# An attention kernel whose output products move from one run of its pipeline into five

## The chip, the cores and the metric

The kernel runs on one core of a Trainium2 chip. The metric is the time of one execution on the device in microseconds (us), and the number for a kernel is the median of several executions. The core's engines are named as in the profile: PE is TensorE (matmuls, and PEld its loading of weights), DVE is VectorE, ACT is ScalarE, POOL is GpSimd, SP is SyncE, which here only issues transfers. Each engine executes its own list of instructions in order, and the engines wait for each other on semaphores.

## The reference

One attention layer with a residual, for 8 batches of N = 512 rows and D = 512 columns, 16 heads of 64, with one set of keys and values for all heads, all in float32. A small network over relative positions, once per launch, gives the bias. Cut to its core:

```python
xn = ln(x, g_norm)
q = (xn @ Wq).reshape(b, n, HEADS, DIM_HEAD).transpose(0, 2, 1, 3)
kv = xn @ Wkv
k, v = kv[..., :DIM_HEAD], kv[..., DIM_HEAD:]
# one null key and value is put ahead of k and v
q = l2norm(q) * q_scale
k = l2norm(k) * k_scale
sim = einsum('bhid,bjd->bhij', q, k) * SCALE + attn_bias   # causal, masked
attn = softmax(sim, axis=-1)
out = einsum('bhij,bjd->bhid', attn, v)
out = out.transpose(0, 2, 1, 3).reshape(b, n, HEADS * DIM_HEAD)
return x + ln(out @ Wout, g_out)
```

## The kernel before

Rows stand on the 128 partitions, so a batch has four tiles of rows, numbered t = 0 to 3. The 16 heads are worked on as eight pairs. Float32 accuracy on PE comes from splitting: each operand of a projection is a high and a low part (`xt_hi`, `xt_lo`, `wo_hi`, `wo_lo` and so on), and three products of parts are added up in one bank. A projection of a tile of queries (`q0` for heads 0 to 7, `q1` for heads 8 to 15) is 12 matmuls; the output product of a tile of rows, called `c` in the tables, is 8 pairs times 3, and one more for the null value, 25 matmuls.

The work is a software pipeline written by hand. Its unit is a run (b, p), batch b and pair p, and each engine has a function `run` that issues its part of it. `ORDER` lists the steps of a run for PE: 'qk' is the eight score tiles of the next pair (two matmuls each, into the banks `ps_s`), 'pt' the five groups of transposed probabilities of the present pair (into `ps_pt`, from where DVE or ACT copies them to `pts`), 'pv' its three values products (into `ps_o`, read at the end of the run), 'qt' the turned keys once a batch. At the places called 'fill' the table `FILL` puts, by pair, the work that is not of the heads: `xt` is a transposed tile of x for the next batch, `kv`, `nul`, `kvn`, `nn` its keys and values, `q0` and `q1` the projections, `pnt` the null probabilities, and `c` the output products of the batch before (offset -1). So all four `c` stand in run 0, which also does the first pair of the new batch. The other engines do what belongs to a filling place some steps later or earlier: `DVE_STAGES`, `ACT_STAGES` and `POOL_STAGES` give, for each piece of work, the distance in steps. A `c` has five operations after PE: DVE reads the statistics (L1146) and combines them (L1148), and then makes the first operation on the bank (L1150); POOL adds eps and takes a power (L875); DVE multiplies by that and adds the row of x, which lies in `res` (L1156). A score tile gets its bias and its row maximum on DVE (L1189), its exponential on ACT (L832); POOL multiplies by the reciprocal of the sum (L945).

All filling work goes through two banks, `ps_g0` and `ps_g1`, used in turn in the order of the table. `claim` waits until the former user of the bank has been read, `drained` until a piece of work has been read.

`iterations` writes out the first batch and the last one and has a loop in between, with the eight runs from (b, 1) to (b + 1, 0) as its body and six passes. The outputs of the pairs go to `ot_hi` (ACT) and `ot_lo` (DVE), with one place for each of the eight pairs; since run 0 writes the place of pair 0 while it also issues the products that read the batch before, ACT waits there for all four `c`:

```python
                        if p == 0:
                            wait(act, c_ps, at(b, T, 0))
                        act.activation(ot_hi[:, p, :], ps_o[:], ACT.Copy).then_inc(oh_made, 1)
```

SP issues the transfers of a run in the order written in its `run`: the bias tile (`load_bias`, L454) and the transposing transfer of queries (`turn_q`) of two runs later, and in run 0 also the rows of x for the residual and the four stores of the output. Tiles of x for the next batch come in runs 1 and 3.

Of the kernel before, what the change touches and what calls it, by code (L numbers as in the profile page):

```python
# [91 lines left out]

DN_AT, PN_AT, DEN_AT, RR_AT, NORM_AT = [5, 10], [5, 17], [5, 15], [9, 18], [9, 19]

QA_AT, QB_AT = 13, 14
# [1174 lines left out]
```

## Time and profile before

| | |
|---|---|
| median of 3 executions | 1206.92 us (1205.5 to 1211.3) |
| the profiled execution | 1211.66 us |
| its span in the trace | 1209.9 us |
| mean granted clock of PE | 0.928 of full speed |
| busy share of the span | PE 83%, DVE 66%, POOL 53%, ACT 49% |

Times in the rows are from the start of the span, which is 1.8 us shorter than the time of that execution. Busy shares are averages over the whole; the runs of a batch differ much, and so the trace is cut run by run, at the end of the values product, which is the last thing that PE does in a run.

### The profile page before, as it was taken

To read this page: it belongs to the slowest core of one execution; us is meant where nothing else is said; L and a number is where in the kernel's file an instruction comes from. 1 tells how busy PE (TensorE), PEld (TensorE's weight loads), DVE (VectorE), ACT (ScalarE), POOL (GpSimd) and SP (SyncE) were. 2 spreads that over 40 slices of the span, in tenths; PEclk is the share of its full clock that TensorE was granted. 3 is DMA by queue.
4 is the path that set the end of the run, shared out by engine and by line. 5 is a ranking of instruction groups with operands and counts; after the bars stand their busy time and mean duration, and the time that the engine had idled before them with its cause. 6 is when DMAs were issued, how large, how long until landed. Compare 5 with 4: busy or idle time off the path is not lost.

```text
span 1209.9 us, 21419 instructions
## 1 busy us (share of the span) xinstructions
PE 1008.2 (83%) x5472; PEld 677.9 (56%) x5472; DVE 798.8 (66%) x2118; ACT 598.7 (49%) x1657; POOL 646.8 (53%) x1255
## 2 busy tenths in 40 slices
PE   0665879899888979898888978898897979899778
PEld 0342446576565746575465755566565755567446
DVE  7644586856676576765767576766767576776763
ACT  4242565644555255543556255553557255553670
POOL 5222575745575374644556364754657364754760
PEclk9877899999898988899799989899799998999999
DMA  5103222222313232123313132132222223132311
GB/s 178 44 18 88 70 70 53 53 71 86 80 44 80 72 95 53 46 69 96 79 27 93 47 98 51 44 96 79 70 53 57 83 71 78 44 87 70 79 44 53
DMA packets 104369, 83.72 MB, mean 69 GB/s; under 512 B 72248, under 2 KB 72768, under 8 KB 104272
## 3 DMA queue, kind: packets, MB, share of 16 engines
q1 hardware_dynamic: 104272, 82.78, 26.3%
q14 instruction: 79, 0.65, 0.2%
q8 instruction: 18, 0.29, 0.1%
HBM read 57.56 MB, written 8.43 MB: 55 GB/s over the span
## 4 chain that ended last, share of the span: by engine, by line
PE 47%; POOL 16%; issue 15%; DVE 13%; ACT 6%; DMA 2%; DVEq 1%; ACTq 0%; POOLq 0%; SPq 0%
PE ps_g L666 12%; PE ps_o L644 10%; PE ps_g L565 10%; POOL pr L945 8%; PE ps_pt L629 5%; POOL rq L875 4%; PE ps_s L619 3%; DVE qss L1122 2%; PE ps_s L620 2%; DVE pr L1189 2%; PE ps_g L559 2%; ACT pr L832 2%; ACT qsq L799 2%; DVE pts L1232 1%; DVE qf L1132 1%
## 5 line engine op out<-in xcount | busy, mean ns | idle before, releaser
L832 ACT ACTIVATE pr<-pr,mn 128x512 f32<-128x512 f32 (+3 forms) x512 | 283.7, 555 | 280.2 <-DVE mn L1189 279.5
L945 POOL TENSOR_TENSOR pr<-pr,rr 128x128 f32<-128x128 f32 (+3 forms) x512 | 362.8, 739 | 0.0
L1189 DVE CUSTOM_DVE_ANT_0 pr<-ps_s,tb,nsn 128x512 f32<-128x512 f32 (+3 forms) x512 | 266.5, 545 | 106.5 <-PE ps_s L620 99.4
L629 PE MATMUL ps_pt<-ident,pr 128*128 128x128 f32 x1280 | 206.7, 288 | 88.7 <-DVE pts L1232 61.2
L629 PEld LDWEIGHTS ps_pt<-ident,pr 128*128 128x128 f32 x1280 | 153.7, 148 | 119.0 <-issue 73.1
L644 PE MATMUL ps_o<-pts,v 128*64 128x512 f32 (+3 forms) x1024 | 188.3, 509 | 0.0
L619 PE MATMUL ps_s<-ka,qa 128*128 128x512 f16 (+3 forms) x512 | 156.9, 306 | 26.4 <-DVE mn L1189 20.4
L875 POOL TENSOR_TENSOR rq<-qssg,half 128x8 f32<-128x8 f32 x64 | 106.8, 1669 | 127.3 <-DVE qssg L1125 127.3
L855 ACT ACTIVATE pts<-ps_pt 128x512 f32<-128x512 f32 x192 | 112.0, 583 | 119.2 <-PE ps_o L644 117.4
L620 PE MATMUL ps_s<-kb,qb 65*128 65x512 f16 (+3 forms) x512 | 154.9, 304 | 0.0
L644 PEld LDWEIGHTS ps_o<-pts,v 128*64 128x64 f32 x1024 | 72.2, 156 | 100.9 <-issue 95.4
L565 PE MATMUL ps_g<-wq_hi,xt_hi 128*128 128x512 f32 x256 | 111.0, 434 | 0.2 <-ACT xs L773 0.2
L619 PEld LDWEIGHTS ps_s<-ka,qa 128*128 128x128 f16 x512 | 49.8, 97 | 104.1 <-DVE mn L1189 47.2
L935 POOL TENSOR_TENSOR den<-rs,pn 128x4 f32<-128x4 f32 x128 | 27.9, 218 | 138.1 <-ACT pn L849 137.8
L565 PE MATMUL ps_g<-wq_lo,xt_hi 128*128 128x512 f32 x256 | 101.4, 396 | 0.0
L666 PE MATMUL ps_g<-wo_hi,ot_hi 128*128 128x512 f32 x256 | 101.3, 396 | 0.0
L666 PE MATMUL ps_g<-wo_lo,ot_hi 128*128 128x512 f32 x256 | 101.3, 396 | 0.0
L666 PE MATMUL ps_g<-wo_hi,ot_lo 128*128 128x512 f32 x256 | 101.3, 396 | 0.0
L565 PE MATMUL ps_g<-wq_hi,xt_lo 128*128 128x512 f32 x256 | 101.3, 396 | 0.0
L832 ACT ACTIVATION_READ_ACCUMULATOR pr<-pr,mn 128x1 f32 x512 | 96.1, 188 | 0.0
L1232 DVE COPY pts<-ps_pt 128x512 f32<-128x512 f32 x128 | 86.7, 677 | 1.9 <-PE ps_pt L629 1.8
L1122 DVE TENSOR_REDUCE qss<-qsq 128x8 f32<-128x512 f32 x64 | 43.8, 685 | 60.8 <-ACT qsq L799 60.0
(143 smaller groups left out, 1499.6 us busy)
## 6 DMA issues: line engine op xcount, KB each, us to landing
tb<-bias_rows SPq DMA_DIRECT2D x64, 512.0 KB, 4.0
xs<-x SPq DMA_DIRECT2D x32, 256.0 KB, 3.9
res<-x SPq DMA_DIRECT2D x32, 256.0 KB, 2.9
out<-res SPq DMA_DIRECT2D x32, 256.0 KB, 2.0
pts<-L_cond_Wq SPq DMA_DIRECT2D x4, 512.0 KB, 5.7
pts<-L_cond_Wout SPq DMA_DIRECT2D x4, 512.0 KB, 3.6
qn<-L_cond_w SPq DMA_DIRECT2D x1, 1024.0 KB, 11.0
qa<-qn SPq DMA_TRANSPOSE x64, 4.5
```

The lines of the kernel that those rows point to most:

```text
L565: mm = pe.matmul(bank, lhs, rhs, start=i == 0, stop=i == len(pairs) - 1)
L619: pe.matmul(o, qa[p % 2][:, h, rows], ka[:, N - S_N[t]:], start=True, stop=False)
L620: pe.matmul(o, qb[p % 2][:, h, rows], kb[0:DH + 1, N - S_N[t]:], start=False, stop=True).then_inc(qk_ps, 1)
L629: mm = pe.transpose(ps_pt[n % 2][:, col + (t - kb_) * P:col + (t - kb_ + 1) * P], pr[:, slot(p, h), at_:at_ + P], ident[:])
L644: mm = pe.matmul(ps_o[h * DH:(h + 1) * DH, kb_ * P:N], v[:, T - 1 - kb_, :], pts[:, (GROUPS * p + g) % PSLOTS, col:col + w], start=kb_ == ...
L666: mm = pe.matmul(bank[:], o[:, q, rows], w[:, q, :], start=False, stop=q == PAIRS - 1 and o is ot_lo)
L832: act.activation(e, e, ACT.Exp, bias=mn[:, s, t:t + 1], scale=-1.0, accum_out=rs[:, s, t:t + 1]).then_inc(exp_done, 1)
L855: act.activation(pts[:, n % PSLOTS, :], ps_pt[n % 2][:], ACT.Copy).then_inc(pt_drained[n % 2], 1)
L875: pool.tensor_tensor(dst, src, half[:, 0:width], ALU.pow).then_inc(ready, 1)
L945: m = pool.tensor_tensor(e, e, rr[:, s, t:t + 1].broadcast_to([P, S_N[t]]), ALU.mult)
L1189: dve.tensor_tensor_reduce(pr[:, s, S_AT[t]:S_AT[t] + S_N[t]], ps_s[i % SBANKS][:, 0:S_N[t]], tb[p % 2][:, h, 0:S_N[t]], 1.0, nsn[:, t, 2 ...
L1232: dve.tensor_copy(pts[:, n % PSLOTS, :], ps_pt[n % 2][:]).then_inc(pt_drained[n % 2], 1)
```

## The change

The four output products of a batch are spread over runs 0 to 3 of the next one, in halves: `c` is the first half, `c+` the second, and likewise for the projections, though only `c0`, `c2`, `c3`, `kv` and `nul` and one projection really have something between their halves. A run has four filling places instead of three, and the order of steps in it is slightly other: the first value product goes ahead of the last group of transposes. The projection `q0` of tile 3 moves from run 6 to run 5. So that runs 0 to 3 can write their outputs while the products still read those of the batch before, `ot_hi` and `ot_lo` have four places more, and batches use the places of pairs 0 to 3 in turn (`place_of`). Since the places depend on whether the batch is odd, the loop body has two batches: three passes of 16 runs. SP stores the outputs of tile 0 to 3 in runs 0, 2, 3 and 4, each behind that run's bias and queries, and loads rows of x in between. After the last batch, runs 0 to 4 stand once more with the products alone.

Beside this, the second layer of the bias network starts one run earlier in the lead-in and has buffers of its own (`zbn6`, `zmv`, `zve`, `zrstd`) in place of those of the rows, a small buffer on POOL is doubled (`nsq`), and the launch sets `dynamic_dma_scratch_size=1024`. The number of matmuls stays the same.

```diff
...
+SPARE = 4
...
-ORDER = [('qk', 0), ('qk', 1), ('fill', 0), ('qk', 2), ('pt', 0), ('qk', 3), ('pt', 1), ('qk', 4),
-         ('fill', 1), ('qk', 5), ('pt', 2), ('qk', 6), ('pt', 3), ('qk', 7), ('qt', 0), ('fill', 2),
-         ('pt', 4), ('pv', 0), ('pv', 1), ('pv', 2)]
+ORDER = [('qk', 0), ('qk', 1), ('fill', 0), ('pt', 0), ('qk', 2), ('qk', 3), ('pt', 1), ('qk', 4),
+         ('fill', 1), ('qk', 5), ('pt', 2), ('qk', 6), ('fill', 2), ('qk', 7), ('pt', 3), ('qt', 0),
+         ('fill', 3), ('pv', 0), ('pt', 4), ('pv', 1), ('pv', 2)]
 STEPS = len(ORDER)
+FILLS = 4
 TILE_OF = [(0, 3), (0, 2), (0, 1), (0, 0), (1, 3), (1, 2), (1, 1), (1, 0)]
 
 
 FILL = {
-    0: [[('c', 0, -1)], [('c', 1, -1)], [('c', 2, -1), ('c', 3, -1)]],
-    1: [[('q1', 1, 0)], [('q1', 2, 0)], []],
-    2: [[('q1', 3, 0)], [], [('xt', 0, 1)]],
-    3: [[('xt', 1, 1)], [], [('xt', 2, 1), ('xt', 3, 1)]],
-    4: [[('nul', 0, 1), ('kv', 0, 1), ('nn', 0, 1)], [('q0', 0, 1)], [('kvn', 0, 1)]],
-    5: [[('q0', 1, 1)], [('q0', 2, 1)], []],
-    6: [[('q0', 3, 1)], [], []],
-    7: [[], [('pnt', 0, 0)], [('q1', 0, 1)]],
+    0: [[], [('c', 0, -1)], [], [('c+', 0, -1)]],
+    1: [[('q1', 1, 0), ('q1+', 1, 0)], [('q1', 2, 0), ('q1+', 2, 0)], [('c', 1, -1), ('c+', 1, -1)], []],
+    2: [[('q1', 3, 0), ('q1+', 3, 0)], [('c', 2, -1)], [('c+', 2, -1)], [('xt', 0, 1)]],
+    3: [[('xt', 1, 1)], [('c', 3, -1)], [('c+', 3, -1)], [('xt', 2, 1), ('xt', 3, 1)]],
+    4: [[('nul', 0, 1), ('kv', 0, 1), ('nul+', 0, 1), ('kv+', 0, 1), ('nn', 0, 1)], [('q0', 0, 1), ('q0+', 0, 1)], [], [('kvn', 0, 1)]],
+    5: [[('q0', 1, 1), ('q0+', 1, 1)], [('q0', 2, 1), ('q0+', 2, 1)], [], [('q0', 3, 1), ('q0+', 3, 1)]],
+    6: [[], [], [], []],
+    7: [[], [('pnt', 0, 0)], [('q1', 0, 1)], [('q1+', 0, 1)]],
 }
...
-    ('xt', 2): [-12, -7, 2], ('xt', 3): [-12, -6, 2], ('c', 0): [1, 2], ('c', 1): [1, 2], ('c', 2): [0, 3],
-    ('c', 3): [3, 4],
...
+    ('c+', 0): [1, 2],
+    ('c+', 1): [2, 4],
+    ('c+', 2): [1, 3],
+    ('c+', 3): [1, 3],
...
-PTS_AT = [3, 6, 10, 10, 14]
-OH_AT, OL_AT = 19, 19
...
+PTS_AT = [3, 6, 10, 10, 15]
...
+OH_AT = 19
+OL_AT = 20
+X_IN_RUN = {3: (3,), 2: (2,)}
...
+STORE_RUN = (0, 2, 3, 4)
+LAST_RUN = STORE_RUN[T - 1]
...
+NET, KV_WEIGHTS = (3, 4, 5), 4
...
-
-    def batch(b):
+    def batch(b, odd):
         for p in range(1, PAIRS):
-            run(b, p)
-
-    for p in range(1, PAIRS):
-        run(-1, p)
-    run(0, 0)
-    batch(0)
-    run(1, 0)
-    with eng.Fori(1, B - 1) as b:
-        batch(b)
-        run(b + 1, 0)
-    batch(B - 1)
-    run(B, 0)
+            run(b, p, odd)
+
+    batch(-1, 1)
+    run(0, 0, 0)
+    batch(0, 0)
+    run(1, 0, 1)
+    with eng.Fori(0, B // 2 - 1) as i:
+        b = i * 2 + 1
+        batch(b, 1)
+        run(b + 1, 0, 0)
+        batch(b + 1, 0)
+        run(b + 2, 0, 1)
+    batch(B - 1, (B - 1) % 2)
+    for p in range(LAST_RUN + 1):
+        run(B, p, B % 2)
...
+def place_of(p, odd):
+
+
+    return PAIRS + p if odd and p < SPARE else p
...
+            def store(b, t):
+                sp.wait_ge(weights, 1)
+                drained(sp, b, "c", t)
+                sp.dma_start(out[bass.ds(b, 1), t * P:(t + 1) * P, :].rearrange("a p d -> (a p) d"), res[t % 2][:]
+                             ).then_inc(out_sent[t % 2], 16)
...
-                if p == 0 and exists(b - 1):
-                    store(b - 1)
+                for t in range(T):
+                    if p == (0 if t < 2 else STORE_RUN[t - 2] + 1) and exists(b - 1):
+                        load_rows(b - 1, t)
                 if p == 1 and exists(b + 1) and not is_lead_in(b):
 
                     load_x(b + 1, (0, 1))
                     sp.wait_ge(weights, 1)
                     sp.wait_ge(kv_ready, at(b, 1, 1))
                     sp.dma_start(mask_u8[DH:DH + 1, :], mask[bass.ds(b + 1, 1), :]).then_inc(mask_in, 16)
-                if p == 3 and exists(b + 1):
-                    load_x(b + 1, (2, 3))
+                if p in X_IN_RUN and exists(b + 1):
+                    load_x(b + 1, X_IN_RUN[p])
+                for t in range(T):
+                    if p == STORE_RUN[t] and exists(b - 1):
+                        store(b - 1, t)
...
-            def project_out(b, t):
-                bank = claim(pe, b, "c", t)
+            def project_out(b, t, part, odd):
                 rows = slice(t * P, (t + 1) * P)
-                if t == 0:
-                    pe.wait_ge(o_drained, at(b, PAIRS, PAIRS - 1))
-                    drained(pe, b, "pnt", 0)
-                pe.matmul(bank[:], pnt[:, rows], nvw[:], start=True, stop=False)
-                for q in range(PAIRS):
-                    if t == 0 and q == PAIRS - 1:
-                        pe.wait_ge(o_drained, at(b, PAIRS, PAIRS))
+                if part == 0:
+                    claim(pe, b, "c", t)
+                    if t == 0:
+                        pe.wait_ge(o_drained, at(b, PAIRS, PAIRS // 2))
+                bank, _ = bank_of(b, "c", t)
+                for q in range(part * PAIRS // 2, (part + 1) * PAIRS // 2):
+                    if t == 0 and q >= PAIRS // 2:
+                        pe.wait_ge(o_drained, at(b, PAIRS, q + 1))
                     for o, w in ((ot_hi, wo_hi), (ot_hi, wo_lo), (ot_lo, wo_hi)):
-                        mm = pe.matmul(bank[:], o[:, q, rows], w[:, q, :], start=False, stop=q == PAIRS - 1 and o is ot_lo)
-                mm.then_inc(c_ps, 1)
-
-            def fill(name, i, b):
+                        pe.matmul(bank[:], o[:, place_of(q, odd), rows], w[:, q, :], start=q == 0 and w is wo_hi and o is ot_hi, stop=False)
+                if part:
+                    if t == 0:
+                        drained(pe, b, "pnt", 0)
+                    pe.matmul(bank[:], pnt[:, rows], nvw[:], start=False, stop=True).then_inc(c_ps, 1)
...
```

The rows of the stage tables that matter here are shown (a distance in steps from the filling place); the others move by a step or two in the same way.

On PE, at the end of run 3 of the loop, before (L619 and L620 are a score tile, L559 the transposed tiles of x, 2 and 3):

```order
L619 MATMUL ps_s1<-ka,qa0 128x128
L620 MATMUL ps_s1<-kb,qb0 128x128
L557 REGISTER_ALU
L559 MATMUL ps_g1<-ident,xs 128x128 x4
L171 REGISTER_ALU
L557 REGISTER_ALU
L559 MATMUL ps_g0<-ident,xs 128x128 x4
```

and at the same place in the changed kernel (L753 is the last matmul of product `c` of tile 3, L702 and L703 the score tile, L712 a group of transposed probabilities, L633 the tiles of x):

```order
L753 MATMUL ps_g0<-nvw,pnt 128x512
L232 REGISTER_ALU
L702 MATMUL ps_s1<-ka,qa0 128x128
L703 MATMUL ps_s1<-kb,qb0 128x128
L232 REGISTER_ALU
L712 MATMUL ps_pt0<-ident,pr 128x128 x4
L232 REGISTER_ALU
L631 REGISTER_ALU
L633 MATMUL ps_g1<-ident,xs 128x128 x4
L232 REGISTER_ALU
L631 REGISTER_ALU
L633 MATMUL ps_g0<-ident,xs 128x128 x4
```

A product now fills ps_g0 shortly ahead of the tile of x that takes the same bank.

On DVE at the end of the same run 3, before (L1189 is the bias, L1226 a copy of turned queries, L1075 reads a tile of x from its bank):

```order
L1189 ISA pr,mn<-ps_s1,tb0,nsn 128x128
L1189 ISA mn 128x1
L1226 COPY qb1<-qa1 64x1024
L1075 TENSOR_TENSOR xt_lo<-ps_g1,xt_hi 128x4x128
L1075 TENSOR_TENSOR xt_lo<-ps_g0,xt_hi 128x4x128
L1195 REGISTER_ALU
L1196 RECIPROCAL rr<-den 128x4
```

and after (L1278 is the bias, L1235 to L1245 the work of product `c` of tile 3, L1164 the tile of x):

```order
L1278 ISA pr,mn<-ps_s1,tb0,nsn 128x128
L1278 ISA mn 128x1
L1234 REGISTER_ALU
L1235 BN_STATS cbn6<-ps_g0 128x6
L1237 BN_AGGR cmv<-cbn6 128x2
L1239 SCALAR_TENSOR_TENSOR ps_g0<-ps_g0,cmv,gout_row 128x512
L1245 SCALAR_TENSOR_TENSOR res1<-ps_g0,crs,res1 128x512
L1317 COPY qb1<-qa1 64x1024
L1164 TENSOR_TENSOR xt_lo<-ps_g1,xt_hi 128x4x128
L1164 TENSOR_TENSOR xt_lo<-ps_g0,xt_hi 128x4x128
L1284 REGISTER_ALU
L1285 RECIPROCAL rr<-den 128x4
```

The four operations on the product stand behind the run's last bias and ahead of the turned queries, the tiles of x and the reciprocal.

On SP, in run 0 of the loop before (L454 is a bias tile, L463 the transposing transfer, L481 the rows of x for the residual, L472 the stores):

```order
L454 DMA tb<-bias_rows 128x2x512
L463 DMA_TRANSPOSE qa<-qn 128x8x128
L171 REGISTER_ALU
L481 ISA
L481 DMA res<-x 128x512
L481 ISA
L481 DMA res<-x 128x512
L379 ISA
L472 DMA out<-res 128x512
```

and after, in run 2 and the start of run 3 (L528 is the bias tile, L537 the transposing transfer, L475 a tile of x for the next batch, L543 the store):

```order
L528 DMA tb<-bias_rows 128x2x512
L535 REGISTER_ALU
L537 DMA_TRANSPOSE qa<-qn 128x8x128
L232 REGISTER_ALU
L475 ISA
L475 DMA xs<-x 128x512
L445 ISA
L543 ISA
L543 DMA out<-res 128x512
L232 REGISTER_ALU
L528 DMA tb<-bias_rows 128x2x512
L537 DMA_TRANSPOSE qa<-qn 128x8x128
```

A store and a load of x now stand between the bias loads of neighbouring runs; before, four stores stood together at the end of run 0.

## Rows read from the trace of the kernel before

**Rows 1.** The page: span, and busy time of each engine.

```profile
span 1209.9 us, 21419 instructions
...
PE 1008.2 (83%) x5472; PEld 677.9 (56%) x5472; DVE 798.8 (66%) x2118; ACT 598.7 (49%) x1657; POOL 646.8 (53%) x1255
```

**Rows 2.** Stretches, runs 0 to 7: length; PE, PEld, DVE, ACT, POOL; clock; DMA.

```profile
663.30:693.56 30.26, 30.25 (x152) 23.11 (x152) 16.33 (x40) 7.89 (x23) 10.76 (x25) 1.00 0.21 64
693.56:710.00 16.44, 12.95 (x77) 8.95 (x78) 10.94 (x30) 9.07 (x25) 9.63 (x17) 1.00 0.45 110
710.00:726.60 16.60, 13.15 (x69) 8.04 (x70) 12.59 (x33) 8.79 (x26) 11.96 (x26) 0.79 0.32 78
726.60:740.79 14.19, 11.26 (x66) 6.20 (x66) 11.63 (x33) 8.70 (x25) 8.10 (x18) 0.88 0.38 90
740.79:758.36 17.57, 16.48 (x99) 12.04 (x99) 8.98 (x29) 9.54 (x26) 7.75 (x14) 1.00 0.11 29
758.36:776.27 17.91, 15.22 (x77) 9.92 (x78) 14.90 (x41) 9.43 (x28) 14.22 (x28) 0.83 0.22 54
776.27:789.73 13.46, 11.13 (x72) 7.05 (x72) 10.19 (x28) 8.36 (x24) 8.17 (x16) 0.98 0.18 37
789.73:801.51 11.78, 10.63 (x70) 7.08 (x70) 8.38 (x27) 8.59 (x25) 7.15 (x16) 1.00 0.45 104
```

**Rows 3.** The chain that ended last, 655 to 800: start, length, what.

```profile
664.40 5.60 PE ps_g L666 x24
...
670.23 0.44 PE ps_pt L629 x4
...
749.45 2.81 PE ps_g L565 x12
```

**Rows 4.** PE in order of time: values products ending runs 0 to 3, last batch.

```profile
1104.27 2.43 PE L644 MATMUL ps_o<-pts,v 128*64 128x512 f32 x16
...
1118.40 2.58 PE L644 MATMUL ps_o<-pts,v 128*64 128x512 f32 x16
...
1132.24 3.84 PE L644 MATMUL ps_o<-pts,v 128*64 128x512 f32 x16
...
1142.81 2.58 PE L644 MATMUL ps_o<-pts,v 128*64 128x512 f32 x16
```

**Rows 5.** DVE, end of run 0: first entry into the loop, and a turn.

```profile
282.18 0.74 DVE L1156 SCALAR_TENSOR_TENSOR res<-ps_g,crs,res 128x512 f32<-128x512 f32 x1
282.84 0.74 DVE L1189 CUSTOM_DVE_ANT_0 pr<-ps_s,tb,nsn 128x512 f32<-128x512 f32 x1
...
694.84 0.74 DVE L1156 SCALAR_TENSOR_TENSOR res<-ps_g,crs,res 128x512 f32<-128x512 f32 x1
697.89 0.75 DVE L1189 CUSTOM_DVE_ANT_0 pr<-ps_s,tb,nsn 128x512 f32<-128x512 f32 x1 [2.31 <-PE ps_s L620]
```

**Rows 6.** PE in order of time, end of run 5.

```profile
770.71 1.09 PE L629 MATMUL ps_pt<-ident,pr 128*128 128x128 f32 x4 [2.69 <-DVE pts L1232]
771.73 4.54 PE L644 MATMUL ps_o<-pts,v 128*64 128x512 f32 x16
```

**Rows 7.** Groups by line: busy us, mean ns of one, idle before.

```profile
L945 POOL TENSOR_TENSOR pr<-pr,rr 128x128 f32<-128x128 f32 (+3 forms) x512 | 362.8, 739 | 0.0
...
L1150 DVE SCALAR_TENSOR_TENSOR ps_g<-ps_g,cmv,gout_row 128x512 f32<-128x512 f32 x32 | 24.3, 759 | 1.1
L1156 DVE SCALAR_TENSOR_TENSOR res<-ps_g,crs,res 128x512 f32<-128x512 f32 x32 | 23.9, 745 | 2.8 <-POOL crs L875 2.8
L1146 DVE BATCH_NORM_STATS2 cbn<-ps_g 128x6 f32<-128x512 f32 x32 | 22.3, 697 | 50.3 <-PE ps_g L666 50.3
...
L875 POOL TENSOR_TENSOR crs<-cve,half 128x1 f32<-128x1 f32 x32 | 17.7, 553 | 2.5
```

**Rows 8.** DVE in order of time, lead-in.

```profile
49.79 0.69 DVE L1065 BATCH_NORM_STATS2 bn<-xs 128x6 f32<-128x512 f32 x1 [1.51 <-DMA xs<-x]
```

**Rows 9.** Waits of SP's queue: sum, count, longest.

```profile
SPq L454 <- DVE mn L1189: 391.9, 42, 17.3
```

More of the change, by code:

```diff
@@ L71 @@
-    7: [[], [('pnt', 0, 0)], [('q1', 0, 1)]],
[8 rows of a table added]
 }
 DVE_STAGES = {
[5 rows of a table removed]
+    ('kvn', 0): [1, 6],
+    ('nn', 0): [2],
+    ('pnt', 0): [3],
+    ('q0+', 0): [0, 8, 11],
+    ('q0+', 1): [1, 5, 10],
+    ('q0+', 2): [-1, 5, 7],
+    ('q0+', 3): [-1, 5, 7],
+    ('q1+', 0): [-3, 6, 10],
+    ('q1+', 1): [1, 6, 10],
+    ('q1+', 2): [1, 6, 9],
+    ('q1+', 3): [3, 5, 7],
+    ('xt', 0): [-13, -7, 3],
+    ('xt', 1): [-8, -5, 4],
+    ('xt', 2): [-13, -8, 2],
+    ('xt', 3): [-12, -7, 2],
+    ('c+', 0): [1, 2],
@@ L95 @@
-QA_AT, QB_AT = 13, 14
-PTS_AT = [3, 6, 10, 10, 14]
-OH_AT, OL_AT = 19, 19
-PT_BY_DVE = (1, 2)
+    ('kvn', 0): [1],
+    ('xt', 0): [-8],
+    ('xt', 1): [-8],
+    ('xt', 2): [-16],
+    ('xt', 3): [-8],
+    ('c+', 0): [0],
+    ('c+', 1): [0],
+    ('c+', 2): [1],
+    ('c+', 3): [1],
+    ('q0+', 0): [1, 7],
+    ('q0+', 1): [1, 6],
+    ('q0+', 2): [1, 7],
+    ('q0+', 3): [2, 5],
+    ('q1+', 0): [2, 3],
+    ('q1+', 1): [2, 3],
+    ('q1+', 2): [0, 7],
+    ('q1+', 3): [-1, 4],
+}
+DN_AT = [5, 10]
@@ L132, in stages @@
 def stages(lags, b, p, step):
-    for d in (-1, 0, 1):
-        for k in range(3):
+    for d in (-2, -1, 0, 1):
+        for k in range(FILLS):
             for name, i, batch in fillers(b, p + d, k):
@@ L181, in general_uses @@
                     for name, i, batch in fillers(b, p, k):
-                        uses[batch, name, i] = len(uses)
+                        if not name.endswith("+"):
+                            uses[batch, name, i] = len(uses)
                 elif what == "qt" and pair(b, p + 2)[1] == 0:
@@ L379, in drained, with rows_turned @@
             eng.wait_ge(g_drained[bank], before + 1)
+        def rows_turned(eng, b):
+            last = {}
+            for t in range(T):
+                last[g_use(2, "xt", t)[0]] = t
+            for t in last.values():
+                drained(eng, b, "xt", t)
         def claim(eng, b, name, i):
@@ L488, in run @@
                     load_weights(KC + 2)
+                if is_lead_in(b) and p == NET[2]:
                     store_table()
@@ L599, in turn_k, with project_q @@
                 mm.then_inc(kt_ps, 1)
-            def project_q(b, c, t):
-                bank = claim(pe, b, f"q{c}", t)
-                if c == 0 and t == 0:
-                    for i in range(T):
-                        drained(pe, b, "xt", i)
+            def project_q(b, c, t, part):
+                if part == 0:
+                    claim(pe, b, f"q{c}", t)
+                    if c == 0 and t == 0:
+                        rows_turned(pe, b)
+                bank, _ = bank_of(b, f"q{c}", t)
                 rows, cols = slice(t * P, (t + 1) * P), slice(c * HC * DH, (c + 1) * HC * DH)
-                products(bank[:], [(xt[:, k, rows], w[:, k, cols]) for k in range(KC)
-                                   for xt, w in ((xt_hi, wq_hi), (xt_hi, wq_lo), (xt_lo, wq_hi))]).then_inc(q_ps, 1)
+                a = products(bank[:], [(xt[:, k, rows], w[:, k, cols]) for k in range(KC)
+                                       for xt, w in ((xt_hi, wq_hi), (xt_hi, wq_lo), (xt_lo, wq_hi))], part)
+                if part:
+                    a.then_inc(q_ps, 1)
             def scores(b, p, i):
@@ L684, in fill, with run @@
                 else:
-                    project_out(b, i)
-            def run(b, p):
+                    project_out(b, i, part, odd)
+            def run(b, p, odd):
                 fb, fp = pair(b, p + 1)
-                if is_lead_in(b) and p == 4:
-                    pe.wait_ge(stage_read, KC + 1)
-                if is_lead_in(b) and p == 5:
+                if is_lead_in(b) and p == NET[2]:
                     network(1)
@@ L946, in normalise, with run @@
                 m.then_inc(normed, 1)
-            def run(b, p):
+            def run(b, p, odd):
                 fb, fp = pair(b, p + 1)
-                if is_lead_in(b) and p == 4:
+                if is_lead_in(b) and p == NET[0]:
                     rstd_of_network(1)
```

130 lines of the change are left out of this document (80 added, 50 removed), and 9 rows, old and new, of tables (ACT_STAGES, DVE_STAGES, POOL_STAGES).

## The prediction

> **What bounds the kernel now.** I read the page first, then the ends of the runs on TensorE (PE), then the busy time run by run, and last the rows around single waits. The page says that PE is busy 83% of the span [rows 1], which hides how unlike the eight runs of a batch are. Cut at the last matmul of each run's values product (PE ps_o L644), one batch reads 30.26, 16.44, 16.60, 14.19, 17.57, 17.91, 13.46 and 11.78 us for runs 0 to 7, 138.2 us together [rows 2]. In run 0 PE is busy for 30.25 of 30.26 us at granted clock 1.00, while ScalarE (ACT) works 7.9 us of it and VectorE (DVE) 16.3: the four output products stand there back to back. 24 of their matmuls take 5.60 us [rows 3], so a product of 25 takes 5.83, four 23.3, and what is left, 30.26 - 23.3 = 6.9 us, is the work that every run has on PE (scores, turned weights, values product). In runs 2, 3 and 5 the granted clock is 0.79 to 0.88, and each of these runs is far longer than its work: run 3 has 6.9 us and three transposed tiles of x at 0.44 [rows 3], 8.2 us, and takes 14.19. Runs with none of the extra work, in the last batch, take 9.3 us (1136.08 to 1145.39, [rows 4]): that is the loop of PE, DVE, ACT and POOL that no run goes below. So the kernel is PE-bound in run 0 and partly in run 4, and bound by chains through DVE and POOL elsewhere.
>
> One more wait repeats. After each turn of the loop DVE starts the first bias of run 1 at 697.89, 2.31 us idle, though its operand is long there; at the first entry into the loop, where no branch is taken, the same instruction follows at once (282.18, 282.84) [rows 5]. Run 1 takes 16.44 us behind a turn [rows 2] and 14.28 without one (1106.70 to 1120.98, [rows 4]): 2.2 us a turn. Six passes have five turns.
>
> **The products move.** Run 0 keeps one product and loses three. At PE's pace it has 6.9 + 5.83 = 12.8 us; PE will wait in its first steps for the biases that DVE still owes to the run before, about 1.2 us, so 14.0: a gain of 16.3 us a batch.
>
> Run 1 gets c1. PE has 6.9 + 2 x 2.8 (a projection is 12 matmuls in 2.81 us, [rows 3]) + 5.83 = 18.4 us. DVE has 10.9 us there now [rows 2] and gets 2.4 (three operations of 0.70 to 0.76, [rows 7], and the aggregate), so it is not the bound. 18.6 against 14.28: a loss of 4.3.
>
> Run 2 gets c2 in two halves. PE has 6.9 + 2.8 + 0.44 + 5.83 = 16.0; now it takes 16.60 at clock 0.79, with PE waiting for DVE. DVE would have 12.6 + 2.4 = 15.0. The halves stand just where PE waits now, ahead of the second head's transposes. I take 16.6, no change.
>
> Run 3 gets c3. PE has 8.2 + 5.83 = 14.1, DVE 11.6 + 2.4 = 14.0. But the order shows that the last transposed tile of x goes to ps_g0, the bank that c3 has just filled. Until DVE has read c3's statistics and made two operations on it, 0.697 + 0.759 + 0.745 = 2.2 us [rows 7] in series behind the last bias, PE stands before that transpose with all three values products queued behind it. From c3's end PE has only 1.0 us to do (a score, two groups of transposes). And DVE comes late: behind c2 it has those 2.2 us and eight more operations of the same class, about 6.5 us, where PE has 3.9 to the run's end, so it enters run 3 some 2.7 us late. PE loses 1.5 us waiting for the first biases and 3 before the bank: 14.1 + 4.4 = 18.5, a loss of 4.3 a batch. Between the bounds (14.1, all hidden; 20.0, the product simply added to 14.19) I choose nearer to the upper one because of this bank.
>
> **The last projection moves** from run 6 to the fourth filling place of run 5. There PE waits now 2.69 us for DVE's copy and then runs at half pace (16 matmuls in 4.54 us, [rows 6], 2.43 in other runs, [rows 4]). The projection's 2.8 us go into that wait. DVE gets 0.86 us more at its end, which the next run's start absorbs. Run 5 stays at 17.9 (bounds 15.3, its PE work, and 20.7). Run 6 has 13.46 - 2.8 at best and 9.3 at least, still with the projection's last two DVE operations and the turned keys: 11.2, a gain of 2.3. Runs 4 and 7 keep their work.
>
> **The halves** add no matmul. Each half has its own start on the accumulating bank; nothing reads between them. The second set of places for the pair outputs (four more) removes the need that all products end before run 0's output is written; it costs nothing but memory. The pow on POOL (0.553, [rows 7]) moves with each c into runs 1 to 3, ahead of a head's four multiplications (4 x 0.739 = 3.0): 0.75 us with its addition. The multiplications are wanted only in the next run's third group of transposes, some 8 us in; without that cover it would cost 0.75 x 3 a batch.
>
> **The loop** has 16 runs a pass instead of 8: three passes, two turns instead of five. Three turns at 2.2 us are 6.6; behind the remaining two, c1 makes run 1 PE-bound and part of the stall may hide (up to 4.4 more). I take 7. Two pages weigh in here. The Trainium skill, Advanced Engine Details and Errata (Control Flow Timing), gives about 108 ns for a compare-and-branch; by it the saving would be 0.3 us. The Trainium skill, Runtime: NRT & Kernel Launch (Instruction fetch mechanics), says that a taken branch whose target is not in the prefetch window stalls for a fetch. By that the trace agrees, with 2.31 us, and the larger saving stands; no run here shows the fetch itself.
>
> **The queue of SP.** Loads and stores of a batch's rows are spread over runs 0 to 4. A store that waits for c0 now stands ahead of run 1's bias load and transposing transfer, and the load of x tile 2 waits for PE at the end of run 2, ahead of run 3's. These feed a run later; SP waits 391.9 us in all before the bias loads [rows 9], since they are issued as soon as buffers free. Cost nothing; up to 2 us a batch if one lands late.
>
> **Lead-in.** The network's second layer goes ahead of the last two tiles of x on DVE, whose idle there is 1.51 us for a transfer [rows 8] and about as much again; and the last projection comes earlier in front of the first transposing transfer. Gain 2 us (0 to 5).
>
> **The sum.** A batch: +4.3 + 0 + 4.3 + 0 - 2.3 - 16.3 = -10.0 us, 7 times = -70. The last batch has empty runs under c2 and c3 (15.1 and 9.3 us, [rows 4]), which PE's work lifts by 1.5 and about 5: 2 us less gain. -68 - 7 - 2 = -77. The profiled execution took 1211.7 us, 4.7 above the median of the three runs: 1135 for it, 1130 for the median.
>
> **Rivals.** (1) The chains give way: waits vanish as PE always has a product at hand, and runs come to their PE work (12.8, 18.4, 16.0, about 15, 17.6, 16.5, 10.5, 11.8 = 118.6, 17 less than 136): 7 x 17 + 9 = 128 less, about 1080. For it speaks run 0, which has no idle now; against it the bank of run 3 and DVE's in-order queue. (2) Half of each moved product is not covered: runs 1 to 3 and 5 at 19, 19.5, 19, 19: 5 worse a batch than forecast, 1165. (3) The change does not do what it says: each product is added whole to runs 1 to 3 (20.1, 22.4, 20.0) and the projection to run 5 (20.7). That gives 137 a batch, no gain but the turns: about 1205. Against it speak PE's waits in exactly these runs. (4) Slower: DVE's queue. Each c stands in it ahead of the reciprocal of the second head, whose POOL multiplications (3.0 us) PE wants in the next run. If a run's DVE tail exceeds the 8 us that the next run's first products cover, every following run starts late by the rest, and the delay is passed on through runs 1 to 4. It decides from 10 us a batch beyond the forecast, 2.5 in each of the four: at 3.5 each the batch is 4 longer than now, 1230. The tail worked out above is 6.5 + 3, with one wait; it is near, so it keeps a chance. (A loop body twice as long could also cost fetch time all along; the straight code of the first batch shows none.)
>
> **Chances.** Forecast 0.58 (1105 to 1150), rival 1 0.18, rival 2 0.14, rival 3 0.04, rival 4 0.06. What a measurement here can tell from no change is about 0.5%, 6 us. Faster 0.90, same 0.04, slower 0.06. The range goes from 1083, within rival 1, to 1172, beyond rival 2; the forecast's own is 1105 to 1150.
>
> **What would show it.** In the profile after: run 0 near 14 us, run 1 near 18.6 and PE without idle in it; in run 3 a wait of PE before its last transposed tile of x for DVE's second operation on an output; run 6 near 11; a stall of DVE behind every second batch only; clock nearer 1.00 in runs 1 to 3. The prediction is wrong if run 2 or 3 exceeds 20 us, if run 5 grows by the whole projection, or if run 0 stays above 16.

## The result, and the profile after

| | before | after |
|---|---|---|
| median | 1206.51 us | 1151.62 us (1148.46 to 1153.84, 4 runs) |
| ratio | 1 | 0.9536, interval 0.9499 to 0.9572 |
| profiled execution | 1211.66 us | 1148.46 us |
| span | 1209.9 us | 1146.7 us |
| mean granted clock of PE | 0.928 | 0.966 |

The change saves 55 us by the medians, where 77 were forecast; 1151.6 lies inside the range (1083 to 1172) and 1.6 beyond the forecast's own (1105 to 1150). Of the 22 us between forecast and median, 8 are spread: the profiled execution of before was the longest of its runs, that of after the shortest, so on the profiled executions 63 us were saved and the miss is 13.5. The rest of the text is about these.

From the page of after come the span, the busy time of the engines, and the queues that bring instructions (transfers, MB, share of the DMA engines' span):

```profile
span 1146.7 us, 21438 instructions
...
PE 971.7 (85%) x5472; PEld 651.6 (57%) x5472; DVE 783.2 (68%) x2118; ACT 597.5 (52%) x1657; POOL 655.9 (57%) x1255
...
q8 instruction: 52, 0.85, 0.3%
q14 instruction: 80, 0.66, 0.2%
```

PE does the same 5472 matmuls in 36.5 us less busy time [rows 1], at a higher mean clock. One batch of the loop cut as in [rows 2], run by run from 0 to 7 (length; PE, PEld, DVE, ACT, POOL; clock; DMA):

```profile
633.36:647.39 14.03, 13.01 (x79) 8.88 (x79) 9.60 (x27) 7.45 (x23) 8.52 (x19) 1.00 0.23 58
647.39:665.84 18.45, 18.45 (x103) 13.38 (x101) 12.34 (x33) 9.14 (x26) 11.24 (x21) 1.00 0.45 129
665.84:682.76 16.92, 16.16 (x93) 11.61 (x93) 13.50 (x36) 8.41 (x24) 11.85 (x24) 1.00 0.15 46
682.76:702.13 19.37, 14.91 (x90) 10.12 (x91) 14.48 (x40) 9.31 (x26) 9.68 (x22) 1.00 0.55 139
702.13:719.87 17.74, 16.55 (x98) 11.91 (x99) 8.87 (x29) 9.69 (x26) 7.93 (x14) 1.00 0.08 18
719.87:736.33 16.46, 15.90 (x88) 10.92 (x88) 15.35 (x39) 10.05 (x29) 13.23 (x25) 1.00 0.24 63
736.33:748.30 11.97, 9.77 (x62) 5.80 (x62) 10.09 (x31) 7.94 (x23) 9.55 (x21) 0.86 0.25 64
748.30:759.79 11.49, 10.76 (x69) 6.63 (x70) 8.05 (x25) 8.46 (x25) 6.92 (x15) 1.00 0.33 73
```

This batch takes 126.4 us; the forecast was 126.2 without a turn. Runs 0, 1, 2, 4 and 7 are within 0.4 us of their terms (14.0, 18.6, 16.6, 17.6, 11.8). That the sum fits as closely is in part luck: runs 3 and 6 are 0.9 and 0.8 us longer than forecast, run 5 is 1.4 shorter. Run 1 has no idle on PE, and the clock of runs 2, 3 and 5 is 1.00, where it was 0.79 to 0.88.

Other batches are longer, in two places. The first is run 1 behind a turn of the loop: 25.48 and 23.98 us in the two batches that follow one, 18.4 in the other four of the loop. PE in order of time (start, us, what, idle before it and what ended that), at each of the two turns, and then the first stretch behind the first turn in the columns of the windows:

```profile
512.12 1.52 PE L727 MATMUL ps_o<-pts,v 128*64 128x384 f32 x12
517.05 0.61 PE L702 MATMUL ps_s<-ka,qa 128*128 128x512 f16 x1 [3.41 <-issue]
517.45 0.63 PE L703 MATMUL ps_s<-kb,qb 65*128 65x512 f16 x1
...
772.33 1.51 PE L727 MATMUL ps_o<-pts,v 128*64 128x384 f32 x12
777.00 0.39 PE L702 MATMUL ps_s<-ka,qa 128*128 128x512 f16 x1 [3.15 <-issue]
```

```profile
513.64:523.20 9.56, 6.15 (x17) 4.41 (x17) 2.71 (x7) 0.60 (x1) 3.31 (x6) 0.64 0.80 130
```

Here PE itself stands, 3.41 and 3.15 us, and waits for nothing that the profile shows. Before, PE went through the turn with at most 0.2 us and only DVE stood [rows 5]. Behind the first of the two the granted clock is 0.64: score tiles take 0.61 instead of 0.39 us. The second is run 3, between 19.32 and 21.60 us, 20.1 in the mean.

### The profile page after: what moved, and what is told of

Same layout as the page of the kernel before. It is cut to its first block, busy times and chain, and to the rows that moved or that the text cites. A ratio compares the mean times of both kernels' runs of the same rounds, so it can differ in the third digit from the quotient of the medians.

```text
span 1146.7 us, 21438 instructions
## 1 busy us (share of the span) xinstructions
PE 971.7 (85%) x5472; PEld 651.6 (57%) x5472; DVE 783.2 (68%) x2118; ACT 597.5 (52%) x1657; POOL 655.9 (57%) x1255
## 4 chain that ended last, share of the span: by engine, by line
PE 53%; issue 15%; DVE 14%; POOL 12%; ACT 4%; DVEq 1%; DMA 1%; POOLq 0%; SPq 0%; ACTq 0%
PE ps_g L749 13%; PE ps_g L641 13%; PE ps_o L727 8%; PE ps_pt L712 7%; POOL pr L1034 5%; PE ps_s L702 4%; PE ps_s L703 3%; DVE pr L1278 2%; DVE qss L1211 2%; POOL rq L963 2%; ACT pr L920 1%; DVE qf L1221 1%; POOL crs L963 1%; PE ps_g L633 1%; DVE cbn L1235 1%
## 5 line engine op out<-in xcount | busy, mean ns | idle before, releaser
L1034 POOL TENSOR_TENSOR pr<-pr,rr 128x128 f32<-128x128 f32 (+3 forms) x512 | 368.6, 750 | 0.0
L1278 DVE CUSTOM_DVE_ANT_0 pr<-ps_s,tb,nsn 128x512 f32<-128x512 f32 (+3 forms) x512 | 267.4, 544 | 92.2 <-PE ps_s L703 83.8
L712 PE MATMUL ps_pt<-ident,pr 128*128 128x128 f32 x1280 | 202.0, 282 | 7.1 <-ACT pts L943 5.3
L702 PE MATMUL ps_s<-ka,qa 128*128 128x512 f16 (+3 forms) x512 | 155.2, 308 | 61.0 <-DVE mn L1278 33.7
L727 PE MATMUL ps_o<-pts,v 128*64 128x512 f32 (+3 forms) x1024 | 173.6, 457 | 20.3 <-DVE pts L1323 8.8
L712 PEld LDWEIGHTS ps_pt<-ident,pr 128*128 128x128 f32 x1280 | 145.5, 143 | 79.4 <-issue 49.9
L703 PE MATMUL ps_s<-kb,qb 65*128 65x512 f16 (+3 forms) x512 | 151.1, 306 | 0.0
L702 PEld LDWEIGHTS ps_s<-ka,qa 128*128 128x128 f16 x512 | 50.4, 99 | 139.4 <-issue 65.1
L749 PE MATMUL ps_g<-wo_hi,ot_hi 128*128 128x512 f32 x256 | 106.3, 415 | 0.0
L727 PEld LDWEIGHTS ps_o<-pts,v 128*64 128x64 f32 x1024 | 59.5, 138 | 73.0 <-issue 54.3
## 6 DMA issues: line engine op xcount, KB each, us to landing
qn<-L_cond_w SPq DMA_DIRECT2D x1, 1024.0 KB, 10.7
```

Source lines behind the costliest of these rows:

```text
L702: pe.matmul(o, qa[p % 2][:, h, rows], ka[:, N - S_N[t]:], start=True, stop=False)
L703: pe.matmul(o, qb[p % 2][:, h, rows], kb[0:DH + 1, N - S_N[t]:], start=False, stop=True).then_inc(qk_ps, 1)
L712: mm = pe.transpose(ps_pt[n % 2][:, col + (t - kb_) * P:col + (t - kb_ + 1) * P], pr[:, slot(p, h), at_:at_ + P], ident[:])
L727: mm = pe.matmul(ps_o[h * DH:(h + 1) * DH, kb_ * P:N], v[:, T - 1 - kb_, :], pts[:, (GROUPS * p + g) % PSLOTS, col:col + w], start=kb_ == ...
L749: pe.matmul(bank[:], o[:, place_of(q, odd), rows], w[:, q, :], start=q == 0 and w is wo_hi and o is ot_hi, stop=False)
L1034: m = pool.tensor_tensor(e, e, rr[:, s, t:t + 1].broadcast_to([P, S_N[t]]), ALU.mult)
```

## The experiments

Each ratio is to the kernel before, run on the same chip in the same hour; the ratio of the changed kernel is 0.9536.

**The loop.** Three kernels separate the length of the loop's body from the products. In the first the changed kernel is written out:

```diff
-    with eng.Fori(0, B // 2 - 1) as i:
-        b = i * 2 + 1
+    for b in range(1, B - 1, 2):
         batch(b, 1)
         run(b + 1, 0, 0)
         batch(b + 1, 0)
         run(b + 2, 0, 1)
```

> The changed kernel with its loop written out, batch by batch, nothing else. Theory F (fetch): with a loop body of two batches PE waits for its own code at each of the two turns (3.41 and 3.15 us idle there, and the run behind is 7.0 and 5.5 us longer than in batches without a turn), so straight code takes 12.5 us off: about 1139, and run 1 is 18.4 in every batch. Rival S: the long run 1 of every second batch has another cause (SP's transfers that start there), or straight code costs fetch time all along: 1150 or more, with long runs 1 in the same batches.

1134.65 us, ratio 0.9376 (0.9329 to 0.9423). Run 1 takes 18.37 us in all seven batches that have the product, and where the turn stood PE goes on at once:

```profile
511.50 1.51 PE L726 MATMUL ps_o<-pts,v 128*64 128x384 f32 x12
512.95 0.39 PE L701 MATMUL ps_s<-ka,qa 128*128 128x512 f16 x1
```

Theory F holds, rival S falls. The trace of the changed kernel also shows transfers of instructions in the pauses: in the window from 513 to 518 us, in which PE stands, the instruction queue q8 moved one of its transfers, and two in that of the second pause. Written out, the kernel has none from 512 to 518 us, where the first turn stood.

```profile
q8 instruction: 1, 0.02, 1.4%
```

The profiled execution is 10.7 us shorter than that of the loop (1137.77), the medians 17; the 12.5 expected lie between the two. In the trace run 1 gives back 13 us and run 3 takes 3.5 of them, where the clock falls behind its wait in five batches of six instead of two.

In the second the kernel before gets a body of two batches, its products untouched:

```diff
-    with eng.Fori(1, B - 1) as b:
+    with eng.Fori(0, B // 2 - 1) as i:
+        b = i * 2 + 1
         batch(b)
         run(b + 1, 0)
+        batch(b + 1)
+        run(b + 2, 0)
```

> The kernel before with a loop body of two batches and three passes, products where they were. Theory F: PE's code no longer stays at hand from pass to pass; its instruction queue moves data throughout the loop and PE itself idles about 3 us at each of two turns, where it had 0.2 before. 11 us of five turns against 6 to 14 of two: 1201 to 1210. Rival T, the forecast's count (a turn costs 2.2 us however long the body is): three turns less, 1200, and no new wait of PE.

1214.98 us, ratio 1.0051 (1.0027 to 1.0074): slower by half a per cent. The page and PE at the two turns:

```profile
q8 instruction: 50, 0.82, 0.3%
q14 instruction: 80, 0.66, 0.2%
```

```profile
551.55 1.95 PE L647 MATMUL ps_o<-pts,v 128*64 128x512 f32 x14
556.82 0.56 PE L622 MATMUL ps_s<-ka,qa 128*128 128x512 f16 x1 [3.32 <-issue]
...
829.00 2.43 PE L647 MATMUL ps_o<-pts,v 128*64 128x512 f32 x16
835.17 0.39 PE L622 MATMUL ps_s<-ka,qa 128*128 128x512 f16 x1 [3.74 <-issue]
```

The longer body alone brings PE's stall and the transfers of q8, 50 against 18 in the kernel before, which had one of them while its loop turned. The same two views of the kernel before, PE at its first turn:

```profile
q8 instruction: 18, 0.29, 0.1%
```

```profile
416.73 0.39 PE L619 MATMUL ps_s<-ka,qa 128*128 128x512 f16 x1 [0.19 <-issue]
```

But the turns are not what makes this kernel slower. By the length of run 1, against 14.4 us without a turn, the two turns cost 5.0 and 3.8 us, 8.8 together. In the kernel before, run 1 takes 16.4 to 16.7 us behind three of the five turns and 18.0 behind the other two, where the clock falls, one of which reads

```profile
555.19:573.19 18.00, 14.43 (x78) 9.53 (x78) 11.09 (x30) 9.15 (x26) 11.03 (x20) 0.91 0.50 118
```

so that five turns cost 14.2 us over the 14.29 without one. Two long turns for five short ones thus save some 5 us here. What costs more is run 7, which is 1.2 to 1.9 us longer in each of the six batches, 8.5 together, with a turn or without: DVE waits 1.5 to 1.7 us there for the transposing transfer, and PE for DVE.

```profile
789.30 0.42 DVE L1229 COPY qb<-qa 64x1024 f16<-64x1024 f16 x1 [1.50 <-DMA qa<-qn]
```

That is why the kernel is slower than theory F's 1201 to 1210 too. Why the transfer lands later is open; the changed kernel does not have this wait, its run 7 takes 11.5 us in all six. So theory F holds for PE's pause and not for the time, and the ratio of this run does not price a turn.

In the third the kernel before is written out in the same way:

> The kernel before with its loop written out. If the five turns cost 2.2 us each, as its run 1 shows (16.5 behind a turn, 14.3 without), 11 us less: 1196. If straight code has to be fetched at a cost, 1207 or more.

1199.97 us, ratio 0.9928 (0.9905 to 0.9952): 8.7 us less (6 to 11), and run 1 takes 14.28 to 14.29 us in every batch. So by the times a turn costs 1.2 to 2.3 us with the short body, and by the length of run 1 from 2.2 us, as read from [rows 5], to 3.7 where the clock falls behind it. With the long body of the changed kernel run 1 is 5.5 and 7 us longer.

**The products.** Back to run 0, with rows and stores of the output beside them:

```diff
-    0: [[], [('c', 0, -1)], [], [('c+', 0, -1)]],
+    0: [[('c', 0, -1), ('c+', 0, -1)], [('c', 1, -1), ('c+', 1, -1)], [], [('c', 2, -1), ('c+', 2, -1), ('c', 3, -1), ('c+', 3, -1)]],
...
```

> The changed kernel with all four products back in run 0 of the next batch (and the rows of x and the stores of the output together there, as before); loop, steps, halves of projections and the projection in run 5 stay. By the run lengths measured with and without products the batch gains 16.2 in run 0 and loses 4.1, 0.7 and 5.2 in runs 1 to 3: without the spreading it is 6.2 longer, seven times 43, so about 1195. Rival: the new order of steps and the projection carry much of the gain, and the products alone matter little: below 1180.

1214.67 us, ratio 1.0032 (1.0009 to 1.0056). The spreading carries the whole gain, and the rest of the change, its gains and losses together, brings nothing. It is 60 us and not 43, because the runs that lose a product do not fall back to their old lengths: run 1 behind run 0 here (the columns of the windows),

```profile
659.19:689.13 29.94, 29.94 (x153) 23.07 (x154) 16.22 (x38) 8.23 (x23) 10.42 (x23) 1.00 0.21 63
689.13:706.23 17.10, 14.60 (x77) 9.27 (x78) 11.95 (x32) 9.37 (x26) 11.49 (x21) 0.90 0.46 138
```

takes 17.1 us, and not the 14.3 of a run without product, at a clock of 0.90 and with a wait of 1.97 before its values product. Without c1 PE has gaps in it.

In one piece instead of halves:

```diff
-    2: [[('q1', 3, 0), ('q1+', 3, 0)], [('c', 2, -1)], [('c+', 2, -1)], [('xt', 0, 1)]],
-    3: [[('xt', 1, 1)], [('c', 3, -1)], [('c+', 3, -1)], [('xt', 2, 1), ('xt', 3, 1)]],
+    2: [[('q1', 3, 0), ('q1+', 3, 0)], [], [('c', 2, -1), ('c+', 2, -1)], [('xt', 0, 1)]],
+    3: [[('xt', 1, 1)], [], [('c', 3, -1), ('c+', 3, -1)], [('xt', 2, 1), ('xt', 3, 1)]],
```

> The changed kernel with the products of tiles 2 and 3 each in one piece at the third place of their run, instead of halves at the second and third. Forecast: halves cost and bring nothing but the place where PE works, 1152. Rival: half a product at the second place covers PE's wait for DVE, and without it 1 to 2.8 us of each of runs 2 and 3 come back, 14 to 39 in all: 1165 to 1190, with a lower clock in these runs.

1164.98 us, ratio 0.9624 (0.9600 to 0.9648). The medians are 13 us apart. Run 2 stays (16.83 against 16.92), run 3 is 3.2 us longer in the batch shown above (3.4 in the mean of six, in a trace of the longest of the four executions):

```profile
692.69:715.27 22.58, 16.72 (x90) 10.54 (x91) 15.05 (x41) 9.31 (x26) 9.86 (x22) 0.92 0.42 115
```

The rival is right for run 3 and the forecast for run 2: PE waits 2.1 us for biases there instead of 0.6, and the clock is 0.92.

**Run 3.** What the forecast said of its bank shows in the batch with the longest run 3. PE at the transposed tiles of x, then the same place three batches later, and DVE ahead of the first:

```profile
432.66 0.60 PE L633 MATMUL ps_g<-ident,xs 128*128 128x128 f32 x4
436.37 0.65 PE L633 MATMUL ps_g<-ident,xs 128*128 128x128 f32 x4 [3.11 <-DVE res L1245]
...
830.54 1.11 PE L633 MATMUL ps_g<-ident,xs 128*128 128x128 f32 x4 [2.48 <-DVE res L1245]
```

```profile
433.40 0.70 DVE L1235 BATCH_NORM_STATS2 cbn<-ps_g 128x6 f32<-128x512 f32 x1
434.25 0.18 DVE L1237 BATCH_NORM_AGGREGATE cmv<-cbn 128x2 f32<-128x6 f32 x1
434.46 0.76 DVE L1239 SCALAR_TENSOR_TENSOR ps_g<-ps_g,cmv,gout_row 128x512 f32<-128x512 f32 x1
435.49 0.75 DVE L1245 SCALAR_TENSOR_TENSOR res<-ps_g,crs,res 128x512 f32<-128x512 f32 x1 [0.27 <-POOL crs L963]
```

PE waits until DVE's second operation is over, 2.48 to 3.11 us, in six batches of six. Behind some of these waits the matmuls run at half pace (1.11 us for four transposes instead of 0.65). Three kernels try to shorten the wait. Product 3 earlier:

```diff
-    3: [[('xt', 1, 1)], [('c', 3, -1)], [('c+', 3, -1)], [('xt', 2, 1), ('xt', 3, 1)]],
+    3: [[('xt', 1, 1), ('c', 3, -1)], [('c+', 3, -1)], [], [('xt', 2, 1), ('xt', 3, 1)]],
```

> The changed kernel with the product of tile 3 one filling place earlier in run 3 (its halves at the first and second place, the third empty). Theory bank: PE's wait of 3.11 us before the last transposed tile of x, for DVE's second operation on that product, goes, run 3 falls from 19.4 to about 16.4, seven times: 1131. Rival DVE: DVE is busy for 14.5 of the 19.4 us there and sets the run anyway; the wait moves elsewhere in the run and no more than 1 us a batch is won: 1145 to 1152.

1159.73 us, ratio 0.9598 (0.9554 to 0.9642): not faster. The theory fails in this form, since the wait does not go. PE, and DVE ahead of it:

```profile
697.63 1.11 PE L633 MATMUL ps_g<-ident,xs 128*128 128x128 f32 x4 [3.13 <-DVE res L1245]
```

```profile
694.63 0.76 DVE L1239 SCALAR_TENSOR_TENSOR ps_g<-ps_g,cmv,gout_row 128x512 f32<-128x512 f32 x1
695.30 0.54 DVE L1159 TENSOR_SCALAR xs<-xs,mv,rstd 128x512 f32<-128x512 f32 x1
695.75 0.69 DVE L1323 COPY pts<-ps_pt 128x512 f32<-128x512 f32 x1
...
696.75 0.75 DVE L1245 SCALAR_TENSOR_TENSOR res<-ps_g,crs,res 128x512 f32<-128x512 f32 x1
```

The last matmul of the product starts 1.6 us sooner into the run (10.1 us after its start, where it was 11.7), but the second operation keeps its place in DVE's list, now behind three others, and PE arrives earlier at the same wait. It is 3.13 or 3.14 us in all six batches, and behind four of them the clock falls. So product 3 alone is not the lever; DVE's list and the operations in series are. The next two take one of these each. ACT makes DVE's two copies in run 3:

```diff
+def by_dve(p):
+    return () if p == 3 else PT_BY_DVE
```

> The changed kernel with the two copies of transposed probabilities that DVE makes in a run (0.69 us each) made by ACT in run 3 alone. Theory DVE queue: DVE comes to product 3 late because it is busy without a gap from the start of the run, and the wait before the last tile of x shortens by what is taken from its list, 1.4 us: seven batches 10, and up to 2 more in batches where the clock fell behind that wait: 1140. Theory bank alone (the wait is set by the two operations behind the product whatever stands ahead): no change.

1148.37 us, ratio 0.9483 (0.9464 to 0.9502), which does not part clearly from the changed kernel. The wait at the place shown above becomes 2.48 us, 0.63 less, and it is 2.48 to 2.52 in all six batches, where the changed kernel had 2.48 to 2.54 in four already. So lateness of DVE lengthened it in two batches, by 0.2 and 0.6, and the 2.48 that are left are the series behind the product. The theory of DVE's queue holds for that small part, that of the bank for the rest. In two of its batches run 3 still takes 20.6 and 23.0 us, at a clock of 0.92 and 0.85.

The first operation writes elsewhere, so that the bank is free sooner:

```diff
+                og = qf[:].rearrange("p a d -> p (a d)") if t == T - 1 else bank[:]
...
-                    dve.scalar_tensor_tensor(bank[:], bank[:], cmv[:, t % 2, 0:1], gout_row[:], ALU.subtract, ALU.mult
-                                             ).then_inc(og_made, 1)
+                    dve.scalar_tensor_tensor(og, bank[:], cmv[:, t % 2, 0:1], gout_row[:], ALU.subtract, ALU.mult
+                                             ).then_inc(done if t == T - 1 else og_made, 1)
...
```

> The changed kernel with one edit: DVE's first operation on product 3 writes to a buffer of the projections that is free in run 3, and so the bank is free one operation and the wait for POOL earlier. Theory bank chain (what is left of the wait with DVE relieved, 2.48 us, is the operations in series behind the product): PE's wait of 3.11 us falls to about 2.1, and the second operation then comes behind it; seven batches 7, and less low clock: 1140 to 1146. Rival: PE meets the same lateness at the next wait, the values product: no change.

1143.43 us, ratio 0.9445 (0.9422 to 0.9468). PE's wait, and the run:

```profile
693.64 0.65 PE L636 MATMUL ps_g<-ident,xs 128*128 128x128 f32 x4 [1.53 <-DVE qf L1243]
```

```profile
678.92:697.40 18.48, 14.92 (x90) 10.12 (x91) 14.66 (x40) 9.34 (x26) 9.73 (x22) 1.00 0.59 144
```

The wait is 1.53 us in six of six, and run 3 takes 18.48 to 18.50 us in all of them, in the batch shown at clock 1.00. The theory of the bank chain holds.

**The projection** back in run 6:

```diff
-    5: [[('q0', 1, 1), ('q0+', 1, 1)], [('q0', 2, 1), ('q0+', 2, 1)], [], [('q0', 3, 1), ('q0+', 3, 1)]],
-    6: [[], [], [], []],
+    5: [[('q0', 1, 1), ('q0+', 1, 1)], [('q0', 2, 1), ('q0+', 2, 1)], [], []],
+    6: [[('q0', 3, 1), ('q0+', 3, 1)], [], [], []],
```

> The changed kernel with the projection of tile 3 back at the first place of run 6. By the forecast it costs nothing in run 5 and 2.3 us in run 6, eight times 18: 1170. Rival: PE's wait in run 5 is filled by it, and without it PE waits there no shorter, so run 5 falls too, by up to 2.8: 1148 to 1155.

1167.86 us, ratio 0.9644 (0.9625 to 0.9662), 13 us longer where 18 were expected. Runs 5 and 6 in the batch that was shown above:

```profile
731.39:747.79 16.40, 14.27 (x77) 9.18 (x77) 15.15 (x39) 9.68 (x28) 13.18 (x24) 0.90 0.23 61
747.79:761.37 13.58, 10.91 (x74) 7.13 (x74) 10.15 (x30) 8.37 (x24) 9.46 (x21) 1.00 0.16 42
```

Run 5 is no shorter without its projection (16.40 against 16.46), and run 6 takes 1.6 us more; in the mean of six batches run 5 is 0.3 us shorter and run 6 takes 2.8 more. The rival falls.

**The lead-in:** the network's second layer begins one run later.

```diff
-NET, KV_WEIGHTS = (3, 4, 5), 4
+NET, KV_WEIGHTS = (4, 4, 5), 4
```

> The changed kernel with the second layer of the bias network starting in run 4 of the lead-in, as before, instead of run 3. The first batch's run 0 ends 6.2 us earlier than before (140.28 against 146.48), where the forecast had 2; with the projection back in run 6 it ended at 142.52, so 2.2 of it are the projection. If the early layer brings the other 4: that end near 144.3 and 1156 in all. Rival: the separate buffers and the moved wait for the weights bring it, the start does not matter: 140.3, and 1152.

1156.1 us, ratio 0.9549 (0.9525 to 0.9573), which the intervals do not part from the changed kernel. In the trace the first run 0 ends at 146.55 us instead of 140.28, as before (146.48), and DVE waits for a tile of x again:

```profile
50.77 0.69 DVE L1154 BATCH_NORM_STATS2 bn<-xs 128x6 f32<-128x512 f32 x1 [1.26 <-DMA xs<-x]
```

That wait is gone in the changed kernel, where tile 2 of x comes to its statistics behind the network, without a wait:

```profile
58.70 0.68 DVE L1154 BATCH_NORM_STATS2 bn<-xs 128x6 f32<-128x512 f32 x1
```

So the place is right, the size is not settled: 6 us in the traces, 1 to 2 by the ratios. The trace is that of one of two executions that took 1163 us, where the other four took 1155 to 1156. Part of the gain is the projection's: with it back in run 6 the first run 0 ended at 142.53 us.

**Together:** straight code, the copies by ACT in run 3, and the bank freed earlier.

> The changed kernel in straight code, with ACT making the two copies of run 3 and the bank freed by the first operation on product 3. Straight code gave 17 us, the copies 3 to 6, the bank 5 if its theory holds: 1125 to 1130. If the waits in run 3 only pass on the lateness: 1134.

1124.27 us, ratio 0.9293 (0.9271 to 0.9316), faster than both kernels and within 1 us of what was expected; run 3 takes 17.86 to 18.21 us.

## Why the prediction was right in sign and 22 us off in size

Sums over the profiled traces, before to after, against the forecast's terms:

| | forecast | measured |
|---|---|---|
| run 0, a batch | -16.3 | -16.2 |
| run 1 without a turn | +4.3 | +4.1 |
| run 2 | 0 | +0.5 |
| run 3, mean of six | +4.3 | +5.9 |
| run 4 | 0 | +0.2 |
| run 5 | 0 | -0.6 |
| run 6 | -2.3 | -1.9 |
| run 7 | 0 | -0.3 |
| turns, whole loop | -7 | -1.6 |
| last batch | -8 | -5.1 |
| lead-in to the end of the first run 0 | -2 | -6.2 |

Runs 0 to 7 are means over the six batches in the loop and beside it. Six times -8.3, the turns, the last batch and the lead-in give -62.7; the first batch (+0.1) and what follows the last (-0.6) complete the 63. The miss of 13.5 us comes above all from run 3 (six times 1.6, 9.5 us) and from the turns (5.4). The lead-in (4.2) and run 5 (3.6) came out better than forecast, so the sum is nearer than its terms, which is luck.

- **Run 0 and run 1** were sized by counting matmuls at PE's pace, with 1.2 us of waiting in run 0 (1.0 in the batch shown), and both came within 0.2 us. In run 1, where PE is busy without a gap, its count is the time.
- **The bank of run 3** was found in the order of instructions and stands in the trace, in the place and with the length that was said (3 us; 2.48 to 3.11). The size of the run was short by 1.6, the largest part of the miss: PE has 14.9 us of work where 14.1 were counted (the 0.44 for a tile of x was read from a row on a group of probabilities, four transposes of the same form), which makes 19.3 to 19.7 in four batches, and in the other two (20.9 and 21.6) the clock falls behind the wait, for which the sum had no term. With a mean of 20.1 the run is at the upper bound of 20.0, the product simply added, and a run 3 beyond 20 us was a sign that the prediction had named of being wrong: it came in two batches of six.
- **The loop is the step whose mechanism failed.** "Three turns at 2.2 us are 6.6" and "I take 7" priced a turn by what one of them costs with a body of eight runs. The term should have asked whether the body still stays at hand for PE. Measured by the length of run 1, the five turns before cost 14.2 us (2.2 to 2.4 in three, 3.7 in two), and the two after 12.6 (5.5 and 7.0): 1.6 us saved, not 7. The prediction named the risk in half a sentence, and set it aside with the straight code of the first batch, which says nothing about turns: written out, both kernels go without PE's pause. The Trainium skill, Runtime: NRT & Kernel Launch (Instruction fetch mechanics), of which the prediction used the sentence on branches, also gives sizes there, 2048 instructions for PE and 512 for most other engines. An estimate from that page of the Trainium skill and [rows 1]: 5472 matmuls and as many weight loads over 64 runs are 171 a run, 1368 for eight runs and 2736 for sixteen. By that size the short body stays within what PE holds and the long one does not. The trace agrees, with 0.2 us of PE's wait at a turn with the one and 3.15 to 3.74 with the other, and q8 with 18 transfers and with 50 or 52. The estimate leaves out PE's register and semaphore instructions; with them the trace of before has 1538 in one batch. No run here shows at which length it tips.
- **The last batch** was an error of addition. It has no projection in run 6, so the forecast's own terms give -16.3 + 4.3 + 1.5 + 5 = -5.5, not -8; measured -5.1. No term was given to its empty runs either, which went from 9.3 to 9.9 us; the kernel with all products back in run 0 has 9.9 in them too, so it is not the products that lengthen them. Why they are longer is open.
- **The halves** were put where PE waits in run 2, by the forecast; they are worth nothing there. They are worth 3.2 us in run 3, by cover and clock, of which the forecast had said nothing. Its sentence that each half has its own start misreads the code: only the first matmul of a product starts the bank, and the second half goes on adding to it. Nothing in the sum hangs on that.
- **The queue of SP** was rightly put at nothing: SP now waits 427 us before the bias loads where it waited 392 [rows 9], without an effect that a run shows: runs 0, 1, 2 and 4 kept their terms within 0.4 us.
- **The lead-in** came out 4 us better in the trace. The wait of 1.51 us [rows 8] was only the visible part: in the trace with the layer late, the first run 0 ends as late as before. How much of it the times bear out is open, as said above.
- **Clock.** That PE would come nearer 1.00 in runs 1 to 3 was said, but only as a sign; the forecast took none of it into the sum. Rival 1 (all chains give way) failed by run 3 above all, which takes 19.3 to 21.6 us where it had 15, and by 1.2 and 1.4 us in runs 0 and 6; the other five are within 1 us of its numbers.
